# One sequence's values, square and head sum moved ahead of the gates, with weights placed anew and the drain reordered

**Profile.** One profiled execution on the slowest core, in us unless ns is written; L12 is line 12 of the kernel. 1 busy time (PEld: TensorE's weight loads), 2 busy tenths in 40 slices (PEclk: granted clock), 3 DMA queues, 4 the chain that ended last, 5 costly groups with the idle time before them and its releaser, 6 DMA issues. The chain is left out here.

```text
span 261.6 us, 5914 instructions
## 1 busy us (share of the span) xinstructions
PE 244.4 (93%) x1912; PEld 227.0 (87%) x1912; DVE 193.0 (74%) x446; ACT 187.0 (71%) x388; POOL 123.5 (47%) x150
## 2 busy tenths in 40 slices
PE   5699997999999999989989988999999999999994
PEld 5586886988989989879879777899999999999994
DVE  5648898897887978978977786566676667677653
ACT  2466877697796885956956864888787788778741
POOL 3424335174480761803804340276666767676500
PEclk9999999999999999999999999999999999999999
DMA  4697265103120121001001001694849595650211
GB/s 124 96 330 284 45 244 142 41 4 43 43 36 8 43 43 40 2 0 43 0 0 43 0 1 44 213 353 120 295 141 335 178 322 183 239 203 0 84 40 40
DMA packets 11673, 29.06 MB, mean 111 GB/s; under 512 B 1408, under 2 KB 6272, under 8 KB 11648
## 3 DMA queue, kind: packets, MB, share of 16 engines
q1 hardware_dynamic: 10880, 26.51, 29.4%
q0 software_dynamic: 768, 2.23, 5.1%
HBM read 24.54 MB, written 4.19 MB: 110 GB/s over the span
## 5 line engine op out<-in xcount | busy, mean ns | idle before, releaser
L539 POOL TENSOR_TENSOR e_lo<-raw,e_hi 128x512 fp32r<-128x512 f32 (+1 forms) x42 | 54.8, 1312 | 29.8 <-ACT e_hi L550 29.6
L1159 PE MATMUL bank<-x_hi,e_hi 128*128 128x256 f32 x176 | 48.7, 277 | 0.1
L1161 PE MATMUL bank<-x_hi,e_lo 128*128 128x256 f32 x176 | 48.6, 276 | 0.0
L1160 PE MATMUL bank<-x_lo,e_hi 128*128 128x256 f32 x176 | 48.6, 276 | 0.0
L550 ACT ACTIVATE e_hi<-raw 128x512 fp32r<-128x512 f32 (+2 forms) x96 | 47.2, 498 | 0.0
L1123 DVE TENSOR_TENSOR bank<-am,bank 128x256 f32<-128x256 f32 (+1 forms) x48 | 20.6, 429 | 24.9 <-ACT am L772 23.1
L550 ACT ACTIVATE o_hi<-bank 128x256 fp32r<-128x256 f32 (+1 forms) x64 | 28.0, 437 | 7.7 <-DVE bank L1123 4.5
L1159 PEld LDWEIGHTS bank<-x_hi,e_hi 128*128 128x128 f32 x176 | 33.0, 188 | 0.3 <-DVE x_lo L1095 0.3
L1161 PEld LDWEIGHTS bank<-x_hi,e_lo 128*128 128x128 f32 x176 | 33.0, 188 | 0.0
L1160 PEld LDWEIGHTS bank<-x_lo,e_hi 128*128 128x128 f32 x176 | 33.0, 188 | 0.0
L772 ACT ACTIVATE am<-bank 128x256 f32<-128x256 f32 (+1 forms) x48 | 18.3, 382 | 17.2 <-PE bank L1161 16.7
(11 more groups left out here) (131 smaller groups left out, 690.1 us busy)
## 6 DMA issues: line engine op xcount, KB each, us to landing
raw<-w SPq DMA_DIRECT2D x16, 768.0 KB, 5.6
raw<-w SPq DMA_DIRECT2D x8, 640.0 KB, 4.6
sg<-scratch SPq DMA_DIRECT2D x8, 256.0 KB, 4.6
scratch<-h SPq DMA_DIRECT2D x14, 128.0 KB
out<-v_sb SPq DMA_DIRECT2D x7, 256.0 KB, 4.1
raw<-w_attn SPq DMA_DIRECT2D x2, 512.0 KB, 6.2
raw<-w_attn SPq DMA_DIRECT2D x1, 528.0 KB, 4.8
raw<-w_o SPq DMA_DIRECT2D x1, 512.0 KB, 3.9
```

Of the source, the lines that this page charges most:

```text
L539: nc.gpsimd.tensor_tensor(e_lo[:, a:a + n], raw[1 - s][:, a:a + n], e_hi[:, a:a + n].bitcast(f32), ALU.subtract).then_inc(w13_lo_done, 1)
L1159: mm(out, wh, xh, start=k == 0, stop=False)
L1160: mm(out, wh, xl, start=False, stop=False)
L1161: last = mm(out, wl, xh, start=False, stop=k == n - 1)
```

**Old kernel.**

| | before |
|---|---|
| time, median of 3 runs | 263.26 us (263.23 to 263.36) |
| profiled execution, its own time | 263.36 us |
| span of the profiled execution | 261.6 us |
| TensorE busy | 244.4 us (93%), 1912 matmuls |
| VectorE busy | 193.0 us (74%) |
| ScalarE busy | 187.0 us (71%) |
| GpSimd busy | 123.5 us (47%) |
| granted TensorE clock | full speed in all 40 slices |
| start to start of the 512-wide matmuls with `wa_hi`, `wa_lo` | 0.23 us (87.91 to 90.47 us of the span) |
| first matmul of the experts | 165.82 us |

**Computes.**

```python
h = base_weight.T[x] + lora_A[x] @ lora_B
n = layernorm(h)
q, k, v, g = n @ Wq, n @ Wk, n @ Wv, n @ Wg
gk = log_sigmoid(n @ gk_w1 @ gk_w2 + gk_b2) / 16          # gates
b  = cumsum(gk, within each chunk of 64)
o  = causal linear attention of q*exp(b)/sqrt(dk), k*exp(-b), v, with a state carried over the chunks
o  = o / sqrt(mean(o*o) + eps) * g_norm_w * g * sigmoid(g) # mean per head of 128
h  = h + o @ Wo
n2 = layernorm(h)
h  = h + expert[token's slot]( silu(n2 @ w1) * (n2 @ w3) ) @ w2
```

**Modification.**

- TensorE, steps 2 to 7: the values of the first sequence of pair `bk` come before the gates instead of behind them.
- ScalarE, steps from 2 on: the square of that sequence's outputs comes before the log-sigmoid. In the last step the table load stands before the second normalization, and the first expert's last chunk is split in the drain, between the two squares.
- VectorE: the head sum of that sequence comes between the statistics and the aggregation of the second norm, ahead of the log-sigmoid.
- GpSimd: the first expert's remainder waits for the first norm's `xn_done`; the last of them comes behind the last pair's head scales.
- Placement: `wa_hi` and `wa_lo` are 64 elements wider in each of two rows, with gaps of 32 before the gate columns; `e_hi` and `e_lo` are 32 elements wider, and the `w2` part stands 32 elements further. All tiles allocated behind these move too.
- Drain: TensorE transposes `og` of pair 6 before the second-norm transposes of pair 5. VectorE does the second residual of pair 6 before the last `o_lo`, and puts the first addition of pair 7 between its statistics and its aggregation.

```diff
-PAD = 16
+PAD2, PADW = 48, 32
...
-        wa_hi = sb("wa_hi", [P, KT, WCOLS - RANK], f32r)
-        wa_lo = sb("wa_lo", [P, KT, WCOLS - RANK], f32r)
+        wa_hi = sb("wa_hi", [P, KT, WCOLS - RANK + 2 * PADW], f32r)
+        wa_lo = sb("wa_lo", [P, KT, WCOLS - RANK + 2 * PADW], f32r)
...
-        e_hi = sb("e_hi", [P, RAW + 2 * PAD], f32r)
-        e_lo = sb("e_lo", [P, RAW + 2 * PAD], f32r)
+        e_hi = sb("e_hi", [P, RAW + 64], f32r)
+        e_lo = sb("e_lo", [P, RAW + 64], f32r)
...
-            COL_Q, COL_K, COL_G, COL_V = 0, D, 2 * D, 2 * D + NV
+        COL_Q, COL_K, COL_G, COL_V = 0, D, 2 * D + PADW, 2 * D + PADW + NV
...
 # GpSimd
                 if first_chunk(i - 1):
+                    pool.wait_ge(xn_done, i + 1)
                     split_first(i - 3)
...
+            for t in range(2):
+                head_scales(NP - 1, t)
             split_first(FC - 1)
-            for t in range(2):
-                head_scales(NP - 1, t)
...
 # ScalarE, step
+                if not opened(fw) and not second:
+                    square(bk, 0)
                 log_sigmoid(fw)
...
-                square(bk, 0)
+                if second:
+                    square(bk, 0)
                 if late(fw):
                     decays(fw)
                     square(bk, 1)
                     v_copy(fw, 0)
+                    table_set(TABLE_SILU)
                     second_normed(cc)
                     v_copy(fw, 1)
                     x2_high(cc)
-                    table_set(TABLE_SILU)
-                    split_high(i)
                     return
...
 # ScalarE, drain
             square(L, 0)
+            split_high(L)
             square(L, 1)
...
 # VectorE, step
                 if on(cc):
                     second_residual(cc)
-                    second_norm(cc)
+                    second_stats(cc)
+                    sums(bk, 0)
+                    second_aggr(cc)
...
                 log_sigmoid(fw)
                 if late(fw):
                     running_sums(fw)
-                    sums(bk, 0)
                     gated_qk(fw)
...
                 first_residual(en)
-                sums(bk, 0)
+                if not on(cc):
+                    sums(bk, 0)
                 running_sums(fw)
...
 # VectorE, drain
             o_low(L, 0)
+            second_residual(M)
             o_low(L, 1)
-            second_residual(M)
-            second_norm(M)
...
+            second_stats(M)
             close_h2(0)
+            second_aggr(M)
...
 # TensorE, steps 2 to 7
                 else:
+                    values(bk, 0)
                     gates(fw)
-                    values(bk, 0)
                     values(bk, 1)
...
 # TensorE, drain
             scores(L)
+            o_transpose(M, 0)
             xt2(M - 1)
-            o_transpose(M, 0)
```

More of the change, by code:

```diff
@@ L279, in split2 @@
         def split2(c):
-            return slice(W13 + PAD + c * D, W13 + PAD + (c + 1) * D) if isinstance(c, int) else bass.ds(c * D + (W13 + PAD), D)
+            return slice(W13 + PAD2 + c * D, W13 + PAD2 + (c + 1) * D) if isinstance(c, int) else bass.ds(c * D + (W13 + PAD2), D)
         def rows2(c):
@@ L524, in _ @@
                 step(i)
-            split_first(FC - 1)
             for t in range(2):
                 head_scales(NP - 1, t)
+            split_first(FC - 1)
             wait_apart(pool, mv2_done, NP - 1, pool_passed)
@@ L673, in step @@
                     act.wait_ge(wa_v_in, 16)
-                    copy(wa_hi[:, :, WQKG - RANK:], wa_raw[:, :, WQKG:]).then_inc(wa_hi_done, 1)
+                    copy(wa_hi[:, :, COL_V:COL_V + NV], wa_raw[:, :, WQKG:]).then_inc(wa_hi_done, 1)
                     act.wait_ge(wa_g_in, 16)
-                    copy(wa_hi[:, :, WQK - RANK:WQKG - RANK], wa_raw[:, :, WQK:WQKG]).then_inc(wa_hi_done, 1)
+                    copy(wa_hi[:, :, COL_G:COL_G + NV], wa_raw[:, :, WQK:WQKG]).then_inc(wa_hi_done, 1)
+                if not opened(fw) and not second:
+                    square(bk, 0)
                 log_sigmoid(fw)
@@ L814, in _, with wa_low @@
             wo_scaled, wo_hi_done = sem("wo_scaled"), sem("wo_hi_done")
-            def wa_low(part, cols):
+            def wa_low(part, cols, at):
                 dve.wait_ge(wa_hi_done, part)
-                own = slice(cols.start - RANK, cols.stop - RANK)
+                own = slice(at, at + cols.stop - cols.start)
                 nc.vector.tensor_tensor(wa_lo[:, :, own], wa_raw[:, :, cols],
@@ L927, in second_residual, with second_stats @@
                                         wo_ps[:, :].rearrange("p (t d) -> p t d", t=2), ALU.add).then_inc(h2_done, 1)
-            def second_norm(j):
+            def second_stats(j):
                 need(dve, mv2_done, j)
@@ L932, in second_norm, with second_aggr @@
                 norm_stats(h2, 0, stats2, bn2_done)
+            def second_aggr(j):
                 need(dve, shift2_done, j)
@@ L974, in one_normed @@
                                         ALU.subtract, ALU.mult).then_inc(done, 1)
-            wa_low(1, slice(RANK, WQK))
+            wa_low(1, slice(RANK, WQK), COL_Q)
             open_lr_low(0)
@@ L1019, in step @@
                 if opened(fw):
-                    wa_low(2, slice(WQKG, WCOLS))
-                    wa_low(3, slice(WQK, WQKG))
+                    wa_low(2, slice(WQKG, WCOLS), COL_V)
+                    wa_low(3, slice(WQK, WQKG), COL_G)
                     first_residual(en)
```

**Effect.** Change in run time: -1.3%.

The kernel after takes 259.90 us (median of 4 runs, 259.70 to 259.94) where the kernel before takes 263.25 us: a ratio of 0.9865, 95% interval 0.9853 to 0.9877, or 3.35 us less. The forecast was 262.4 us with 260.8 us as the lower end of its range, so the gain is nearly four times the one that was forecast.

The account below looks back on a forecast made before the run. TensorE was taken to bound the kernel, busy 244.4 of 261.6 us with no matmul removed. Drain -1.3, steps +0.8 and addresses -0.4 summed to -0.9 us, giving 262.4 us, range 260.8 to 264.0.

Parts of the forecast that it names:

- The main cause of the gain: GpSimd's remainder of the first expert: said to start already after the event it is now told to wait for; counted nothing.
- The middle steps: Steps 2 to 6: TensorE arrives 0.3 us sooner but is held for the copy of values; about +0.2 us a step, +0.8 in all.
- The drain: After the loop: second residual sooner, some 0.5 us; table load out of ScalarE's way, ending TensorE's 0.78 us wait; together -1.3 us.
- The placement: New weight addresses: no row prices them; half a microsecond allowed either way, leaning to -0.4 us.
- The strongest way to a slower end: Middle steps: ScalarE and VectorE pace all, losing 0.5 us each, 2.5 in five, against 1.3 drain gain: 264.4 us; slower 0.19.

**Why the prediction was wrong.**

**The main cause of the gain was counted as nothing.** One line makes GpSimd wait, before its remainder of the first expert's weights, until VectorE has normalized the next pair (`xn`). The forecast said that the remainder already starts after that event, and gave the line no term. Added alone to the kernel before, the line took the time from 263.41 to 260.84 us, 2.57 us of the 3.35: steps 5 and 6, each counted from one pair's scores to the next pair's, lost 2.66 us, and the drain grew by 0.3. Without it, in these two steps, GpSimd's 128x512 subtraction began 0.06 us ahead of VectorE's two 128x256 `xn` instructions, which then took 2.12 us instead of 0.74. VectorE's next products and the `o_lo` subtraction were late by that much, TensorE waited 1.25 and 1.11 us for `o_lo`, and these steps took 18.75 us where the others took 17.4. With the line they take 17.4 us in the kernel before and 17.5 us after; with the line alone taken out of the kernel after they take 18.9 us again.

The Trainium skill has this rule on its page "SBUF — State Buffer", section "Who interferes with whom": VectorE and GpSimd share one pair of ports that a `tensor_scalar` in its two-port mode and any GpSimd instruction hold exclusively, whole instruction by whole instruction, and the later one is blocked. The trace agrees: the first `xn` instruction, a `tensor_scalar`, took 1.37 us in step 6 before (from 128.23 us), until 0.15 us after GpSimd's subtraction was over (128.17 to 129.46 us), and the second ended 0.15 us after GpSimd's next one. Which mode `xn` ran in, and so whether the ports are the reason, no run here shows; that `xn` is slow beside the subtraction, and not apart from it, is shown. Not everything of VectorE's is held up so: in step 4 the `o_lo` subtraction, which reads one operand from PSUM, took its usual 0.69 us beside GpSimd's 0.74 us subtraction.

**How it was missed.** The rows that the forecast gives for the steps are all of one step, step 4, and it says that the others are taken to be like it. In step 4 the remainder starts at 94.52 us, 1.7 us behind the end of `xn`, because GpSimd issues two gathers first. The last two steps of the loop have no gather. The list of waits did hold the sign: three waits of TensorE for `o_lo`, of which 1.25 and 1.11 us fall into steps 5 and 6, the third into step 1 and none into step 4 (columns: engine, tile and line, waited for, us in total, times, longest):

```profile
PE bank L1312 <- DVE o_lo L878: 3.1, 3, 1.3
```

The distances of the same matmul from step to step (17.4, 17.4, 17.4, 18.8, 18.7 us) would have shown it in one line.

**The middle steps: the mechanism was right, and so nearly was the size.** The forecast had TensorE arrive sooner and then wait for the copy of the values, since the head sum in the second norm's path delays it: 0.2 us a step, 0.8 us in all (five steps at 0.2 would be 1.0). The trace has that very wait, 0.24 to 0.28 us for `v_sb` in steps 3 to 6, and steps 2 to 4 are 0.18 to 0.20 us longer. With the old order put back in the kernel after, the time is 258.32 instead of 259.90 us: the order costs 1.58 us, double the 0.8 forecast. Steps 2 to 6 are 1.0 us of it. What was left out is step 7, 0.4 us, where TensorE waits 0.53 us for `kg` at its end, and the drain, 0.28 us, where it waits 0.46 us for `og`; neither wait is there with the old order. That it is the head sum which delays the copy is the forecast's reading; it was not moved alone.

**The drain: nearly right.** The forecast was -1.3 us, 0.5 from the second residual taken ahead of the last `o_lo` and the rest from the table load. The drain took 20.75 us before and 19.82 after, -0.93 us, which holds the +0.3 us of the added GpSimd wait and the +0.28 us of the new order in the steps. With the old order in the steps it took 19.54 us, and 21.06 us in the kernel before with the GpSimd wait, which has that order too: -1.5 us for the drain's own changes. TensorE's 0.78 us wait for `og` before the last transposes is gone, as forecast. How the 1.5 us divides between the residual and the table load was not tested.

**The placement: right way, too small.** The forecast leaned to -0.4 us with half a microsecond either way, as no row priced it. Put alone on the kernel before, it gave -0.99 us (263.44 to 262.45); taken out of the kernel after alone, it cost 1.12 us (259.90 to 261.02). In the kernel after all of it is in the experts: the 272 down products, those with `w2`, start 113.5 instead of 117.5 ns apart. The attention steps gave nothing: they are as long after as with the old places put back, within 0.04 us.

**The sum.** -2.57 (wait) -1.5 (drain) -1.1 (placement) +1.58 (order) is -3.6 us, against the -3.35 measured. Had the forecast given the wait its 2.6 us and left all else, it would have said 259.8 us. That would have been luck in part: it had the order's cost 0.8 us too small and the gains of placement and drain together 0.9 us too small, and these misses cancel.

**The strongest way to a slower end** was that ScalarE and VectorE set the pace of all middle steps and lose 0.5 us in each. Their path did get longer, and TensorE did wait for it, but by 0.2 us a step. (Its own terms, +2.5 and -1.3 us, give 264.5 us, not the 264.4 stated.)

What stays open is why the placement changes the pace. With only the `w2` part put back, the up products (those with `w1` and `w3`) also slowed, to 117 or 118 ns, and the time was 262.96 us; with everything put back it was 261.02 us. That the down products' pace goes with the whole placement is shown by the kernel after, with and without it; which address does it, and through what, is not. The pace also changed with no change of the program: the kernel before with the new places took 262.4 to 262.6 us in five executions and 265.95 us in a sixth, with all experts' matmuls 118 ns apart.

**What to carry to other kernels.**

Before a line of a change is called idle, look at every iteration that it acts in, and first at those where some other work drops out: a wait can be idle in steps with a gather and worth 1.3 us in each step without one. List the distance of one marker instruction from step to step; steps that are longer than their neighbours with the same work are where the gain lies. Look also for a VectorE and a GpSimd instruction that the same event lets start: here a `tensor_scalar` and a 128x512 subtraction began 0.06 us apart, and the first took 1.4 us longer for its pair. Keeping them apart cost 0.85 us of idle time on GpSimd, which had it to spare in these steps, and 0.3 us in the drain.

**What the runs showed of the hardware.**

- A GpSimd instruction that starts beside VectorE's 1.24 us running sum is held up too: the 128x4 `ms` took 0.95 us instead of 0.19 before, and in the kernel after, where it comes sooner, the 128x4 `rr` behind it took 1.85 us instead of 1.01. First the kernel before, then after:

```profile
104.44 1.23 DVE L899 TENSOR_TENSOR_SCAN gk<-keep,gk 128x520 f32<-128x520 f32 x1
104.71 0.95 POOL L491 TENSOR_SCALAR ms<-ss 128x4 f32<-128x4 f32 x1 [0.45 <-issue]
```

```profile
105.21 0.19 POOL L495 TENSOR_SCALAR ms<-ss 128x4 f32<-128x4 f32 x1
...
105.28 1.24 DVE L907 TENSOR_TENSOR_SCAN gk<-keep,gk 128x520 f32<-128x520 f32 x1
105.48 1.85 POOL L498 TENSOR_TENSOR rr<-ms,minus_half 128x4 f32<-128x4 f32 x1
```

- The same 128x256 matmuls of the experts run at two paces, about 113.5 or 117.5 ns from start to start, at a granted clock of 1.00 in both. The up products have 113 ns and the down products 118 ns in the kernel before, both have 113 ns after, and both have 118 ns in the profiled executions of two of the experiments. Of the kernel before with the new places, five executions took 262.4 to 262.6 us and that one 265.95 us; 800 matmuls at 4.4 ns are 3.5 us. The 256-wide matmuls with `wa_hi` and `wa_lo` have two paces as well, 118 ns in step 4 of the kernel before and 114 ns after; they have 114 ns with the old places put back too, so there it isn't the placement alone. Columns of these two lines: stretch, length, busy time and count by engine, granted clock, DMA share, GB/s; first the kernel after, then the kernel before with the new places.

```profile
200.00:210.00 10.00, 10.00 (x91) 10.00 (x90) 6.65 (x18) 8.15 (x22) 7.00 (x6) 1.00 0.69 251
```

```profile
200.00:210.00 10.00, 10.00 (x87) 10.00 (x86) 6.84 (x18) 7.62 (x21) 6.92 (x6) 1.00 0.64 212
```

In the same ten microseconds TensorE issues 91 matmuls or 87, at full clock and never idle in both. No run here tells what chooses between the two paces. The executions with all experts' matmuls at the slow one, as far as their times and two traces tell, came only in the two kernels with the new places and without the added GpSimd wait, six of ten and one of six; of eight executions with both, none was slow. That is too little to call either a cause.
